# Sixteen instead of nineteen iterations of group 0's lone Sinkhorn chain ahead of group 1's chain

### Which function is being tuned?

```python
def step(carry, _):
    u, v = carry
    u = -logsumexp(Z + v[..., None, :], axis=-1)
    v = -logsumexp(Z + u[..., :, None], axis=-2)
    return ((u, v), None)
(u, v), _ = scan(step, (u0, v0), None, length=50)
H_res = (1 - g) * I + g * exp(Z + u[..., :, None] + v[..., None, :])
x_mixed = einsum('btij,btjc->btic', H_res, x_streams)
y_distributed = einsum('btc,btn->btnc', x_pre @ W_branch, H_post)
x = x + x_mixed + y_distributed
```

### What was edited?

It sets the number of iterations that group 0's chain is to have done when `split_steps` ends from 19 to 16. The total of either chain stays 294 steps.

```diff
-SINK_AHEAD = 19
+SINK_AHEAD = 16
```

### Where does the old version spend its time?

The page is one execution under the profiler, slowest core; times in us unless marked ns, Lnnn a source line. Parts: engine busy times, 40 slices in busy tenths (PEclk is TensorE's granted clock), DMA queues, the critical chain, the costliest instruction groups (busy, mean ns, idle before and its releaser), DMA issues. The chain is left out here.

```text
span 316.2 us, 4551 instructions
## 1 busy us (share of the span) xinstructions
PE 276.9 (88%) x1328; PEld 157.6 (50%) x1328; DVE 258.4 (82%) x1177; ACT 116.5 (37%) x271; POOL 53.1 (17%) x91
## 2 busy tenths in 40 slices
PE   0899999999949999949799999959999997697895
PEld 0443444545636575529775644438474442453461
DVE  0258800899999999999978889999999999878656
ACT  1012303354417643229101000007376886655500
POOL 8200000000000000000000000008354664680000
PEclk9999969999986999996989999996999997999999
DMA  5931690000000000000000000000000000472006
GB/s 162 274 116 22 218 394 4 2 1 1 1 2 1 0 1 2 1 0 0 0 3 0 0 3 1 0 0 0 0 2 1 1 0 0 114 229 61 3 0 265
DMA packets 8121, 14.92 MB, mean 47 GB/s; under 512 B 3240, under 2 KB 3384, under 8 KB 7712
## 3 DMA queue, kind: packets, MB, share of 16 engines
q1 hardware_dynamic: 6480, 11.84, 10.9%
q0 software_dynamic: 1328, 2.78, 3.3%
q10 hardware_dynamic: 288, 0.01, 0.0%
HBM read 9.38 MB, written 2.10 MB: 36 GB/s over the span
## 5 line engine op out<-in xcount | busy, mean ns | idle before, releaser
L368 POOL TENSOR_SCALAR w_base<-c,d_inv 128x512 f32<-128x512 f32 x4 | 3.2, 812 | 203.9 <-DVE c L1245 203.9
L1140 DVE TENSOR_REDUCE sk_s<-Pm 128x16 f32<-128x64 f32 x161 | 33.4, 235 | 1.1
L1144 DVE RECIPROCAL sk_r<-sk_s 128x16 f32<-128x16 f32 x160 | 33.1, 235 | 1.1
L489 PE MATMUL bank<-w_ffn,w_base 128*128 128x512 f32 (+1 forms) x96 | 34.0, 507 | 0.0
L452 PE MATMUL bank<-w,X 128*128 128x512 f32 x64 | 32.5, 637 | 0.0
L1148 DVE TENSOR_TENSOR Pm<-Pm,sk_r 128x64 f32<-128x64 f32 x160 | 30.7, 219 | 1.2
L594 PE MATMUL bank<-X,fold_base 128*128 128x512 f32 x64 | 28.8, 592 | 0.0
L565 PE MATMUL bank<-fold_base,X 128*128 128x512 f32 x64 | 28.4, 592 | 0.0
L1030 DVE TENSOR_TENSOR X<-bank,X 128x512 f32<-128x512 f32 x16 | 10.5, 686 | 19.8 <-PE bank L385 19.7
L489 PEld LDWEIGHTS bank<-w_ffn,w_base 128*128 128x128 f32 x96 | 16.2, 198 | 14.7 <-issue 14.7
L841 ACT ACTIVATE bank<-l,thr_up 128x512 f32<-128x512 f32 x28 | 18.9, 682 | 6.1 <-DVE l L1261 6.0
(11 more groups left out here) (221 smaller groups left out, 515.4 us busy)
## 6 DMA issues: line engine op xcount, KB each, us to landing
w_ffn<-in_w_ffn SPq DMA_DIRECT2D x1, 2304.0 KB, 10.2
out_x<-c SPq DMA_DIRECT2D x8, 256.0 KB, 2.1
X<-in_x SPq DMA_DIRECT2D x4, 256.0 KB, 6.5
X<-in_x SPq DMA_DIRECT2D x1, 1024.0 KB, 10.5
w<-in_w POOLq DMA_DIRECT2D x1, 1024.0 KB, 9.1
w_base<-in_w_base SPq DMA_DIRECT2D x1, 1024.0 KB, 4.9
mixed<-w_base SPq DMA_DIRECT2D x16, 64.0 KB, 2.7
mixed<-w_base POOLq DMA_DIRECT2D x16, 64.0 KB, 2.4
```

The source lines that it names most:

```text
L489: last = pe.matmul(bank[fold_bank(k)][:, 0:n1 - n0], lhs, w2_ffn[:, c, n0:n1], start=(c == 0), stop=(c == C - 1))
L1140: dve.tensor_reduce(sk_s[:, g], src, X_AXIS, ALU.add).then_inc(sk_step[g], 1)
L1144: dve.reciprocal(sk_r[:, g], sk_s[:, g]).then_inc(sk_step[g], 1)
```

### What were the times without the change?

| | before |
|---|---|
| median of 3 runs | 320.11 us (317.5 to 320.42) |
| the profiled execution, its own time | 317.89 us |
| its span in the profile | 316.2 us |
| PE busy | 276.9 us, 88% |
| DVE busy | 258.4 us, 82% |
| ACT busy | 116.5 us, 37% |
| POOL busy | 53.1 us, 17% |
| mean granted clock of PE | 0.946 |

### What was predicted before the run?

VectorE, working without a break on the two Sinkhorn chains, was taken to release the rest, with TensorE limiting group 1's update start: 320.1 - 2.2 = 317.9 us, put at 317.8 us for the clock, range 315.3 to 320.3 us.

### What happened to the run time?

Faster: a run takes 1.3% less time than it did.

| | before | after |
|---|---|---|
| median of 20 runs each | 318.41 us | 316.91 us |
| ratio of undisturbed runs | | 0.9867 (95%: 0.9827 to 0.9907) |
| the profiled execution, its own time | 317.89 us | 316.02 us |
| its span in the profile | 316.2 us | 314.3 us |
| PE busy | 276.9 us | 271.0 us |

By that ratio the changed kernel is faster by 1.3%, which on 318.41 us is 4.2 us; by the medians of all runs it is faster by 1.5 us. The times scatter by more than that: those of the changed kernel lie between 310.67 and 322.73 us (one of 1566.1 us aside), with mean clocks of TensorE from 0.972 to 0.936, and those of the kernel before between 314.63 and 320.49 us (one of 975.84 us aside). The longer runs are those with more time at the lower clock, and the ratio of undisturbed runs goes by the shorter ones of each kernel, seven of the changed kernel's twenty.

A forecast was written before the change was run, and what follows sets the result against it.

The forecast's parts named there:

- 18 steps in pairs instead of alone, group 0's H 1.0 us later: Group 0's Sinkhorn chain on VectorE: 18 steps leave the lone stretch (4.1 us) and join the pairs (5.1 us).
- The last lone run of 4.9 us disappears, and group 1's H comes 3.9 us earlier: End of group 1's chain on VectorE: about 18 lone steps, 189.21 to 194.13 us, vanish; H moves by 1.0 - 4.9 us.
- TensorE takes back part of it: Group 1's transposes: TensorE is free only at 208.5 us, so VectorE's updates begin near 209.1 instead of 211.26 us.
- stays 1.0 us late: TensorE starts group 0's transposes 1.0 us later and keeps that delay to the end of group 0's layer-2 work.
- the step from 317.9 to 317.8 us: TensorE may lose less to its lower clock, since the 2.40 us wait goes.
- carries through: From group 1's update to about 270 us VectorE is packed and POOL follows, so 2.2 us reach the end.
- The way to the slower side: Longer TensorE idling keeps its clock low through all group 0's transposes: about 5 us lost, 323 us; slower by over 1%: 0.06.

### Why was the prediction right in direction and too small?

**The main cause of the measured outcome.** The changed kernel is faster because group 1's Sinkhorn chain is closed 5.4 to 5.6 us earlier behind the first rms instruction (137.7 to 137.8 us before, 132.3 to 132.4 us after, two traces each), and group 1's mixing, transposes and update follow from it. With 18 small steps put back just ahead of that closing, it went back to 137.2 us, the update came 3.1 us later again, and the ratio to the kernel before was 1.0019 (0.9937 to 1.0100) instead of 0.9867, though the median of its four runs, 316.68 us, lies beside the changed kernel's 316.91 us. The changed kernel's own update comes 3.5 to 3.8 us earlier than before. Two parts make this up, and a pair of kernels that held TensorE's clock with unread products tells them apart, in one trace of each: 2.15 us are the schedule's, and 1.6 us are TensorE's clock.

**18 steps in pairs instead of alone, group 0's H 1.0 us later: right.** It came 1.03 us later, 84.95 to 85.98 us, and 1.05 us in the second traces.

**The last lone run of 4.9 us disappears, and group 1's H comes 3.9 us earlier: right, with the clock held.** It came 4.0 us earlier there (136.25 to 132.27 us), and 5.4 to 5.6 us earlier in the kernels as they are, the rest being the clock's. In the trace the closing of group 1 follows the last product of group 0's layer 2 with nothing between. Sixteen is the number at which this run becomes empty, since the 18 steps moved are the 18 that it held.

**TensorE takes back part of it: right.** In the changed kernel VectorE waits 1.76 us for TensorE's transposes ahead of group 1's update. With the clock held in both kernels the update started 2.15 us earlier, where 2.2 were forecast.

**TensorE "stays 1.0 us late": wrong, and this is the step that failed.** The prediction took the lengths of TensorE's work from the old trace as given, and put what its clock might give back at 0.1 us, in the step from 317.9 to 317.8 us. Between the closings of the two chains lies the gating product of group 0, and it is on the path. It took 5.61 and 5.44 us in the old order, part of it at 1.2 GHz, and 3.94 us in all four traces of kernels with 16 or 13 iterations ahead and nothing in TensorE's idle time. Instead of 1.0 us later, TensorE came to the end of its work for group 0 0.7 us earlier (205.59 - 55.01 = 150.58 us and 207.53 - 56.29 = 151.24 us behind the first rms), and 0.4 us earlier in the second traces. With the clock held in both kernels it came 0.9 us later (149.65 us in the old order, 150.59 us in the new), as forecast. Unread products ahead of this product gave the old order 1.6 us at the update with no change of the schedule.

**The gain "carries through" to the end: right only at full clock.** With the clock held, 2.15 us at the update were 1.9 us at the end. Without it 3.5 to 3.8 us at the update were 2.3 to 2.5 us when layer 2 of group 1 was done. That this is again near the forecast 2.2 us is luck: the clock gave 1.6 us ahead of the update, and 1.1 to 1.5 us were lost again behind it. There the changed order has its own low stretch: TensorE finishes group 1's gating product early, waits 2.37 us for VectorE, and then takes 3.68 instead of 1.98 us for the products behind it, on which the scores depend. In the old order the low stretch fell into group 1's gating product (6.54 us), for which VectorE did not wait. Behind this, the spreading products of layer 3 took 3.67 us in one trace of the old order and 6.41 us in the other, 5.37 and 6.07 us in the new, and the end moves by as much. So the traces of the new order end 0.2 to 3.2 us ahead of those of the old, and the runs of one kernel differ more than the kernels do.

**The size.** The ratio of 0.9867, on 318.41 us, is 314.2 us, under the range of 315.3 to 320.3 us; the median of all 20 runs, 316.91 us, lies in it. The 2.3 to 2.5 us that the traces show before layer 3 lie between the 1.5 us of the medians and the 4.2 us of the ratio. What made the changed kernel's shortest runs short (310.67 and 311.00 us, at a mean clock of 0.972) isn't shown, since neither was traced. Low stretches that fall off the path could do it, and so could the spreading products (3.7 to 6.4 us in these traces) and the stages ahead of the first rms, which took 52.6 to 56.3 us in ten traces and in which the change has no part.

**The way to the slower side: it did not come, and isn't ruled out.** Low clock during all of group 0's transposes was to cost 5 us. TensorE did idle for 12.5 us ahead of them, but the clock was back at 0.95 in the stretch from 148 to 152 us, with the transposes running from 142.7 to 155.5 us. They ended 1.6 us later, 100.5 instead of 98.9 us behind the first rms, and the update of X followed only the 1.0 us by which H was late. With the clock held there in the old order, they ended 1.8 us earlier and that update did not move, since VectorE's own instructions stand between. But in the changed kernel that update began at 99.2 us, ahead of the last transposes' end, so a longer low stretch might have delayed it; no run shows one.

**What stays open.** How much of the 4.2 us of the ratio is the change's, beyond the 2.3 to 2.5 us in the traces, isn't known. Why the clock falls at group 0's gating product in the old order and not in the new isn't settled. TensorE's idle time ahead of it doesn't order the cases: 1.89, 2.39 and 2.45 us with the fall, 1.15, 1.32, 1.61, 2.45 and 2.69 us without. It held in three traces of the old order without enough fill and in five of the new, no more.

### What carries over to other kernels?

When two dependent chains share an engine, a step costs less beside the other chain than alone (0.283 us for a pair of steps, 0.23 to 0.27 us for one alone); take steps out of the lone stretches until the last lone run is empty or the next stage's input isn't there yet, and no further. When a wait or a stage moves, look at the granted clock of every TensorE stage on the path behind it, since its length in the old trace may be that of the lower clock. Where runs of one kernel scatter by more than the gain, compare traces from a common instruction on, stage by stage, and use a pair of kernels with the clock held to tell the schedule's part from the clock's.

### What did the runs show of the hardware that was not expected?

TensorE's idle time before a stage does not tell its clock: after 12.5 us of idle time the clock was 0.50 at the transposes and was back at 1.00 before the next stage, and after a wait of 2.69 us the gating product ran at full clock while after 1.89 us it did not.

Unread products in six idle stretches, which merely keep TensorE busy, made the old kernel 1.2% faster (ratio 0.988, 0.980 to 0.996), about as much as the schedule change did (0.9867). At the gating product they held the clock in the trace in which they filled nearly all of the idle time ahead of it (0.31 us left, product 3.94 us) and not in the one in which 2.45 us were left (5.50 us).

Eighteen dependent VectorE instructions of 0.21 to 0.27 us took 4.9 us, 0.27 us each. Two chains in turn took 0.142 us an instruction (36 us, 254 instructions), and the single record was no longer for it: 217 to 233 ns on average by operation, beside 225 to 253 ns in the chain alone.
